# The second half of a router moved among gated products and expert steps, and one product carried across the image border

## The diff under test

VectorE's `router` is cut into four functions. `router_first` (12 steps, up to the gap between the two largest logits) stays where it was; then come two gated products, `router_second` (4 steps), and the other two gated products. `router_share` and `router_combine` run at steps 1 and 4 of expert chunk 3. The LayerNorm sums, the guesses and `scale_rows` of that chunk move to other steps: `ln_sum` 0 and 1 from step 1 to steps 2 and 3, the guess with the second of them, `scale_rows` 0 and 1 from steps 4 and 5 to 6 and 7, the second guess from step 6 to 7. On ScalarE the squares of group 1 go from step 1 to step 2, `ln_high` 0 from step 6 to 7 and `ln_high` 1 from step 7 to behind the last Gelu. On TensorE the centring of token group 3 goes from step 3 to step 4, and the last second product of image m runs after step 1 of the next pass's chunk 0; VectorE's addition of it runs at step 2 there.

```diff
 # ScalarE, end of body
-                hidden(m, 3, {1: when(c, lambda: ln_square(c.n * 2, 0, first)),
+                hidden(m, 3, {1: when(c, lambda: ln_square(c.n * 2, 0, [0])),
+                              2: when(c, lambda: ln_square(c.n * 2, 0, [1])),
                               4: when(c, lambda: ln_square(c.n * 2, 0, [2])),
                               5: when(c, lambda: ln_square(c.n * 2, 0, [3])),
-                              6: when(c, lambda: ln_high(c.n * 2, [0])),
-                              7: when(c, lambda: ln_high(c.n * 2, [1]))})
+                              7: when(c, lambda: ln_high(c.n * 2, [0]))})
+                if c is not None:
+                    ln_high(c.n * 2, [1])
                 if a is not None:
                     turn_weights(a)
 # VectorE
-            def router(a):
+            def router_first(a):
...
                 step(v.tensor_tensor(gap, m2, m1, ALU.subtract))
+
+            def router_second(a):
...
                 step(v.tensor_tensor(oh2[:], lg2[:], bc(m2, E), ALU.is_equal))
                 step(v.tensor_tensor(oh2[:], oh2[:], order, ALU.mult))
                 step(v.tensor_reduce(k2, oh2[:], AX.X, ALU.max))
                 step(v.tensor_tensor(oh2[:], oh2[:], bc(k2, E), ALU.is_equal))
 
+            def router_share(a):
...
                 dve.wait_ge(r_weights, a.n * 2 + 2)
                 for oh, weight in ((oh1, r1), (oh2, r2)):
                     step(v.scalar_tensor_tensor(out=oh[:], in0=oh[:], scalar=CS, in1=bc(weight, E), op0=ALU.mult,
                                                 op1=ALU.mult))
+
+            def router_combine(a):
...
                 step(v.tensor_tensor(lg[:], oh1[:], oh2[:], ALU.add))
...
-            def body(c, a, m):
+            def body(c, a, m, left):
...
-                between = {1: when(a, lambda: scale_rows(a, 2)), 2: when(a, lambda: scale_rows(a, 3))}
+                between = {1: when(a, lambda: scale_rows(a, 2)),
+                           2: lambda: (add_experts(left, NCK - 1), when(a, scale_rows, a, 3)())}
...
                 if a is not None:
-                    router(a)
+                    router_first(a)
                 if c is not None:
                     L = c.n * 2
-                    for ck in range(NCK):
-                        gated(c, ck)
-
-                experts(m, 3, {1: when(c, lambda: (ln_sum(L, 0), ln_sum(L, 1), guess_root(c, 0))),
-                               4: when(c, scale_rows, c, 0),
-                               5: when(c, lambda: (scale_rows(c, 1), ln_sum(L, 2))),
-                               6: when(c, lambda: (ln_sum(L, 3), guess_root(c, 1)))})
-                add_experts(m, 3)
-
-            pipeline(body)
+                    gated(c, 0)
+                    gated(c, 1)
+                if a is not None:
+                    router_second(a)
+                if c is not None:
+                    gated(c, 2)
+                    gated(c, 3)
+                if c is None and a is not None:
+                    router_share(a)
+                    router_combine(a)
+                experts(m, 3, {1: when(a, router_share, a), 2: lambda: ln_sum(L, 0),
+                               3: lambda: (ln_sum(L, 1), guess_root(c, 0)), 4: when(a, router_combine, a),
+                               5: lambda: ln_sum(L, 2), 6: lambda: (scale_rows(c, 0), ln_sum(L, 3)),
+                               7: lambda: (scale_rows(c, 1), guess_root(c, 1))} if c is not None else {})
+
+            pipeline_late(body)
+            add_experts(image(B - 1), NCK - 1)
 # TensorE
                     if h == 1 and p > 0:
                         second(m, ck, p - 1)
                     elif h == 1 and before is not None:
-                        second(m, before, NP - 1)
+                        second(*before, NP - 1)
...
-                experts(m, 0, between)
+                experts(m, 0, between, before=(left, NCK - 1) if left is not None else None)
...
                 experts(m, 3, {1: centre_first,
-                               3: when(c, lambda: centre_tokens(*into1, last, x1_ready, c.n * NCK, None, 0)),
+                               3: when(c, lambda: centre_tokens(*into1, [2], x1_ready, c.n * NCK, None, 0)),
+                               4: when(c, lambda: centre_tokens(*into1, [3], x1_ready, c.n * NCK, None, 0)),
                                6: when(a, turn_weights, a)})
-                finish(m, 3)
```

More of the change, by code:

```diff
@@ L74 @@
 R_GAP = 12
+R_SECOND = 16
+R_SHARE = 18
 R_CHAIN = 20
@@ L113, in pipeline, with pipeline_late @@
         body(image(it + 1), image(it), image(it - 1))
+def pipeline_late(body):
+    for it in range(-1, B + 1):
+        body(image(it + 1), image(it), image(it - 1), image(it - 2))
 def wait(eng, sem, value):
@@ L921, in gated @@
                                        in1=gate_sb[ck % 2][:], op0=ALU.mult, op1=ALU.mult).then_inc(conv_gated, 1)
-            def router(a):
+            m1, k1, m2, gap, r1, k2, r2 = (top[:, i, :] for i in range(7))
+            order = desc_sb.unsqueeze(1).to_broadcast([TL, NT, E])
+            def router_first(a):
                 step = Chain(dve, r_chain, a.n * R_CHAIN)
-                m1, k1, m2, gap, r1, k2, r2 = (top[:, i, :] for i in range(7))
                 flat = "p t e -> p (t e)"
-                order = desc_sb.unsqueeze(1).to_broadcast([TL, NT, E])
                 for h in range(2):
@@ L944, in router @@
                 step(v.tensor_tensor(gap, m2, m1, ALU.subtract))
+            def router_second(a):
+                step = Chain(dve, r_chain, a.n * R_CHAIN)
+                step.k = R_GAP
                 step(v.tensor_tensor(oh2[:], lg2[:], bc(m2, E), ALU.is_equal))
@@ L948, in router @@
                 step(v.tensor_tensor(oh2[:], oh2[:], bc(k2, E), ALU.is_equal))
+            def router_share(a):
+                step = Chain(dve, r_chain, a.n * R_CHAIN)
+                step.k = R_SECOND
                 dve.wait_ge(r_weights, a.n * 2 + 2)
@@ L953, in router @@
                                                 op1=ALU.mult))
+            def router_combine(a):
+                step = Chain(dve, r_chain, a.n * R_CHAIN)
+                step.k = R_SHARE
                 step(v.tensor_tensor(lg[:], oh1[:], oh2[:], ALU.add))
@@ L1292, in first @@
                     o = h * HALF + ck * CK
-                    if ck > 0 or j >= 2:
-                        pe.wait_ge(h_act, (m.n * NCK + ck) * 2 * NP + j - 1)
+                    wait(pe, h_act, (m.n * NCK + ck) * 2 * NP + j - 1)
                     for part in range(2):
@@ L1310, in experts @@
                         first(j + 1)
-                    if ck > 0 or j >= 2:
-                        pe.wait_ge(hg_ready, (m.n * NCK + ck) * 2 * NP + j - 1)
+                    wait(pe, hg_ready, (m.n * NCK + ck) * 2 * NP + j - 1)
                     if ck == 0 and j == 0:
@@ L1354, in body @@
                 experts(m, 1, {3: when(a, context, a), 5: when(a, fold_query, a), 7: when(a, fold_out, a)})
-                experts(m, 2, {3: when(a, attention_out, a, first), 5: when(a, attention_out, a, last)}, before=1)
+                experts(m, 2, {3: when(a, attention_out, a, first), 5: when(a, attention_out, a, last)}, before=(m, 1))
                 if a is not None:
@@ L1410, in body @@
                 experts(m, 3, {1: centre_first,
-                               3: when(c, lambda: centre_tokens(*into1, last, x1_ready, c.n * NCK, None, 0)),
+                               3: when(c, lambda: centre_tokens(*into1, [2], x1_ready, c.n * NCK, None, 0)),
+                               4: when(c, lambda: centre_tokens(*into1, [3], x1_ready, c.n * NCK, None, 0)),
                                6: when(a, turn_weights, a)})
-                finish(m, 3)
                 if a is None and c is not None:
                     pe.wait_ge(w_ready, 1)
-            pipeline(body)
+            pipeline_late(body)
+            finish(image(B - 1), NCK - 1)
 def kernel(x, L0_conv_weight, L0_conv_A_w, L0_conv_se_w1, L0_conv_se_w2, L1_attn_W_qkv, L1_attn_W_out, L1_attn_b_out,
```

## The program it belongs to

```python
x = x + conv3x3(gn(x), w) * sigmoid(conv3x3(relu(conv3x3(gn(x), se_w1)), se_w2))
t = to_tokens(x)
t = t + attention(layernorm(t))            # 4 heads of 32, softmax over the tokens of k
u = layernorm(t)
probs = softmax(u @ router_w.T)            # 8 experts, top 2, weights normalised to 1
out = t
for e in range(8):
    out = out + combine[:, e:e+1] * (gelu(u @ w1[e] + b1[e]) @ w2[e] + b2[e])
```

## Where the time went without the edit

| what | value |
|---|---|
| median of three runs | 786.51 us |
| the profiled execution: its own time, its span | 786.21 us, 784.4 us |
| busy over the span: TensorE (PE) | 663.3 us, 85% |
| VectorE (DVE) | 500.4 us, 64% |
| ScalarE (ACT) | 422.3 us, 54% |
| GpSimd (POOL) | 242.9 us, 31% |
| stretch 382 to 401 us (19.00 us): PE, DVE, ACT busy | 14.73, 14.38, 11.78 us |
| stretch 401 to 413 us (12.00 us): PE, DVE, ACT busy | 11.42, 9.35, 8.43 us |
| granted TensorE clock in both stretches | 1.00 |
| one `ln_high` (ACT, `split_tok`<-`xln`), mean | 634 ns |
| one `ln_low` (POOL, `split_tok`<-`xln`,`split_tok`), mean | 1249 ns |

### Profiler output for the unedited kernel

The page is one execution under the profiler, slowest core; times in us unless marked ns, Lnnn a source line. Parts: engine busy times, 40 slices in busy tenths (PEclk is TensorE's granted clock), DMA queues, the critical chain, the costliest instruction groups (busy, mean ns, idle before and its releaser), DMA issues.

```text
span 784.4 us, 17364 instructions
## 1 busy us (share of the span) xinstructions
PE 663.3 (85%) x7032; PEld 405.9 (52%) x7032; DVE 500.4 (64%) x1178; ACT 422.3 (54%) x761; POOL 242.9 (31%) x382
## 2 busy tenths in 40 slices
PE   0666797799889997899889997999889988994795
PEld 0444565465556565556556555656546555553342
DVE  6655346775678567866677576865777567355653
ACT  1233463665476656565566546566556547554442
POOL 1133433332350524243252325152343235122000
PEclk9985699899999999999999999999999999996698
DMA  6450205020501214120510232120511000100011
GB/s 180 89 127 1 45 6 126 1 41 6 120 11 43 44 37 96 42 45 3 130 29 15 46 78 53 42 46 7 125 42 29 18 7 2 42 2 1 15 28 41
DMA packets 6511, 36.48 MB, mean 47 GB/s; under 512 B 1248, under 2 KB 1824, under 8 KB 5536
## 3 DMA queue, kind: packets, MB, share of 16 engines
q1 hardware_dynamic: 5152, 28.96, 16.6%
q0 software_dynamic: 1280, 6.42, 3.5%
HBM read 21.19 MB, written 6.42 MB: 35 GB/s over the span
## 4 chain that ended last, share of the span: by engine, by line
PE 59%; DVE 16%; ACT 13%; issue 4%; POOL 4%; DMA 2%; SPq 0%; DVEq 0%; ACTq 0%; POOLq 0%
PE pz L1297 9%; PE py L1281 6%; PE pc L1281 5%; PE pt L1156 5%; PE pc L1110 4%; PE pc L1144 4%; PE pt L1071 4%; ACT split L565 4%; ACT hid L607 3%; PE pb L1207 2%; PE pc L1318 2%; ACT L607 2%; PE pt L1247 2%; PE pb L1318 2%; DVE ss L830 2%
## 5 line engine op out<-in xcount | busy, mean ns | idle before, releaser
L607 ACT ACTIVATE hid<-pz 128x392 f32<-128x392 f32 x256 | 122.7, 503 | 71.4 <-PE pz L1297 69.1
L1297 PE MATMUL pz<-split,w 128*128 128x392 f16 x512 | 129.7, 340 | 23.2 <-ACT hid L607 14.7
L457 POOL TENSOR_TENSOR split_tok<-xln,split_tok 98x512 f16<-98x512 f32 x64 | 78.3, 1249 | 125.1 <-ACT split_tok L556 125.1
L980 DVE TENSOR_TENSOR hg<-pb,hid 128x392 f32<-128x392 f32 x128 | 72.1, 564 | 41.2 <-PE pb L1318 25.0
L980 DVE TENSOR_TENSOR hg<-pc,hid 128x392 f32<-128x392 f32 x128 | 71.9, 561 | 36.0 <-ACT hid L607 23.7
L438 POOL TENSOR_TENSOR xp<-xf,xp 64x784 f16<-64x784 f32 x30 | 48.1, 1634 | 146.2 <-ACT xp L514 146.2
L1297 PEld LDWEIGHTS pz<-split,w 128*128 128x128 f16 x512 | 35.6, 99 | 86.6 <-ACT hid L607 53.0
L575 ACT ACTIVATE expk<-pt 98x512 f32<-98x512 f32 x64 | 37.4, 596 | 54.8 <-PE pt L1156 54.8
L450 POOL TENSOR_TENSOR res<-res,cg 128x392 f32<-128x392 f32 x32 | 31.5, 1016 | 110.5 <-DVE cg L920 110.5
L1281 PE MATMUL pc<-hg,all 128*64 128x392 f32 x256 | 56.7, 522 | 9.0 <-DVE hg L980 9.0
L835 DVE TENSOR_TENSOR xln<-xc,root 98x504 f32<-98x504 f32 x64 | 48.8, 798 | 18.9 <-POOL root L477 18.6
(11 more groups left out here) (213 smaller groups left out, 1236.8 us busy)
## 6 DMA issues: line engine op xcount, KB each, us to landing
xf<-in_x SPq DMA_DIRECT2D x14, 784.0 KB, 8.2
res<-in_x SPq DMA_DIRECT2D x16, 392.0 KB, 11.4
out_y<-t POOLq DMA_DIRECT2D x16, 392.0 KB, 4.3
xs<-xp SPq DMA_DIRECT2D x8, 420.5 KB, 3.9
xs<-xp SPq DMA_DIRECT2D x8, 413.2 KB, 5.4
zsh<-zt SPq DMA_DIRECT2D x72, 12.7 KB
all<-in_pack SPq DMA_DIRECT2D x1, 907.5 KB, 10.0
xf<-in_x SPq DMA_DIRECT2D x2, 448.0 KB, 6.1
```

What stands on the lines that cost most here:

```text
L457: g.tensor_tensor(split_tok[:, t, C:P], xln[:, t, :], split_tok[:, t, 0:C], ALU.subtract).then_inc(done, 1)
L607: s.activation(hid[j % 4][:], pz[j % 2][:, 0:CK], ACT.Gelu, scale=1.0 / (TS * WS)).then_inc(h_act, 1)
L980: v.tensor_tensor(hg[j % 4][:], pw[j % 2][:, 0:CK], hid[j % 4][:], ALU.mult).then_inc(hg_ready, 1)
L1297: last = mm(pz[h][:, 0:CK], w1_16[:, part, p, :], split2[m.par][:, o:o + CK], start=(part == 0), stop=(part == 1))
```

## On the chip

Change in run time: +0.56%.

The kernel after takes 791.28 us (median of 8 runs, 790.98 to 793.09), the kernel before in the same comparison 787.37 us: a ratio of 1.0056, with a 95% interval of 1.004 to 1.0072. It is slower by about 4 us.

The account below looks back on a forecast made before the run. No engine was taken as full at the end of a pass; a chain of waits through VectorE and ScalarE bounds it. The sum was 786.5 - 6.6 (borders) - 1.4 (ends) = 778.5 us, range 770 to 788 us.

Parts of the forecast that it names:

- 6.6 us gained at the six full borders: Between passes: an estimated 1.1 us gained at each of six full borders, taken off 786.5 us.
- 1.4 us at the ends of the run: At the ends of the run: a gain estimated at 1 to 2 us, entered in the sum as 1.4 us.
- Gated products earlier, table load hidden, first Gelu 2.5 us earlier: End of pass: last gated product near 385.6 us, 1.28 us table load under the convolution, first Gelu near 385.5, not 388.02.
- The last multiplication of chunk 3 ends 1.6 us earlier: VectorE, chunk 3: 2.5 us earlier start, moved router pieces of about 2.4 us partly in 2.7 us idle; end 1.6 earlier.
- The scaling of group 2 stays near its old time: GpSimd: low part of group 1 puts 0.63 + 1.25 us before the refinement, eating 1.6 us; scaling stays near 403.5 us.
- TensorE's lead: Border: scaling of group 2 unchanged, but TensorE arrives with more work behind it; estimated 1.1 us gained per full border.
- A slower outcome: Borders: scaling 0.9 us late at each of six, 792 us; slower by over 0.2% in general had chance 0.21.
- VectorE's added pieces at their full length: Chunk 3, cause of the slower case: the moved router pieces cost their full 2.4 us, with none hidden in idle time.

## Looking back

### Why the prediction was wrong

The main cause of the slower time is the path to the scaling of token group 2: scaling 1 on VectorE (`scale_rows` of token group 1), high part 1 on ScalarE (`ln_high`), low part 1 (`ln_low`) and then the second refinement on GpSimd (`root_rows`). The change moved scaling 1 and high part 1 so late that low part 1 stands between the second guess and its refinement, which starts 1.4 us after the guess in place of 0.1, and so late that scaling 1 runs into low part 0 and takes 1.57 us in place of 0.67. A full border, from the last step of the first router part to the key maxima that close chunk 0, grows by this from 32.85 us (34.19 in one of the six of before) to 34.11 to 34.34. With scaling 1 and high part 1 alone put back ahead, and all other parts of the change kept, the kernel took 785.61 us, a ratio of 0.9967 to before in place of 1.0056.

The forecast was 6.6 us gained at the six full borders and 1.4 us at the ends of the run. In the profiled executions (spans of 784.4 us before and 789.6 us after) the six borders became 6.6 us longer, so it is the border that failed. All the rest together became 1.4 us shorter, as forecast, but by luck: its largest part, 1.64 us, stands in a stretch in which nothing was moved and the granted clock differed.

Point by point:

- Gated products earlier, table load hidden, first Gelu 2.5 us earlier: right for the Gelu, which starts 2.58 us earlier. The last gated product ends 1.69 us earlier in place of 2.9, as two router steps meet GpSimd's residual additions and take 1.05 and 1.12 us in place of 0.43.
- The last multiplication of chunk 3 ends 1.6 us earlier: this step failed. It ends 0.44 us earlier (19.84 against 20.28 us behind the start of the last step of the first router part). The sum was built from durations of instructions that had run without the other engine beside them. After the change `router_combine` stands beside the first refinement, which takes 0.71 us longer (4.50 against 3.80 us from the first guess to scaling 0), and scaling 1 beside low part 0, 0.9 us longer: 1.6 us together, more than the 1.16 us that are missing. With low part 0 cut to one token column of eight, scaling 1 fell to 0.72 us, the last multiplication ended 1.3 us earlier than before the change, and the kernel came to a ratio of 0.9966. That the first refinement loses its share is read from the trace; no run isolates it.
- The scaling of group 2 stays near its old time because low part 1 eats the 1.6 us: the mechanism was right and the balance wrong. Low part 1 did come in front of the refinement, but the second guess ended no earlier than before (19.23 against 19.20 us), so nothing was there to pay for it. The refinement started 1.36 us later and the scaling came 1.14 us later. The sum was also not right in itself: 1.88 us more (0.63 + 1.25) against 1.6 us gained leaves the scaling 0.28 us late, near 403.9 us on the time of the trace before and not near 403.5 (403.62 before).
- TensorE's lead is worth 1.1 us a border: failed too; no measured number stood behind this term. From the scaling of group 2 to the key maxima it takes 9.80 us before (10.14 in the one border where the clock fell) and 9.92 to 10.14 after. VectorE has to do that stretch in order, with the carried addition now inside it; with the product put back to the end of the pass it took 9.56 and 9.57 us in the two borders with the higher granted clock (0.95). Even with scaling 1 and high part 1 put back ahead, the borders took 33.09 to 33.11 us, not less than the 32.85 us of before. TensorE's half clock is not the main reason: in that kernel, borders with and without a fall took 33.10 and 33.09 us, and with low part 0 cut short and the order as after 33.25 and 33.24 us.
- A slower outcome had been priced at 792 us, close to what came, but for another cause, VectorE's added pieces at their full length, and its 0.9 us a border does not follow from its own terms: 1.88 us more, less the 0.1 us (2.5 - 2.4) that would then be left of the gain, is 1.8 us. That the number came near is luck. What counted was which GpSimd instruction the pieces ran beside, and the order on GpSimd.
- The product carried over the border is not what made the kernel slower: with it put back to the end of the pass the ratio was 1.0073 (1.0045 to 1.0101), and the scaling of group 2 stayed at 24.2 us. Two of the borders became 0.36 us shorter than with it carried over, the other four 0.2 to 0.4 us longer.

Not foreseen: the first key maxima come 0.97 us later after the change (72.88 against 71.91 us). The trace shows one step of the first image's second guess at 1.13 us in place of 0.17 beside GpSimd's low parts; no run isolates this.

### What to carry to other kernels

When work is moved on VectorE, look up what GpSimd will be doing at the new place; two operations that each had a fixed duration may not have it side by side, and a shift of 0.2 us can decide whether 0.8 us is lost. When an engine runs several chains in program order, find the one that the next stage waits for, and keep work of the other chains (here a low part that comes late) from standing in front of it. A hole that the change closes on one engine is a gain only if no other chain through the same border becomes longer.

### What the runs showed of the hardware

VectorE operations with both inputs in SBUF took longer while GpSimd worked on SBUF data: router steps of 0.43 us took 1.05 and 1.12, a scaling of 0.67 took 1.57; in the last pass, where no residual addition runs, the same router steps took 0.42 and 0.43 us. Multiplications with an input in PSUM took their usual 0.56 us in the middle of a residual addition. A second input in SBUF is not needed for it: with scaling 1 and high part 1 put back ahead, a step of the second guess with one input of 98x16 int32 in SBUF took 1.08 us in place of 0.17 beside low part 1. The Trainium skill, in "SBUF — State Buffer", section "Who interferes with whom", says that a VectorE instruction with two SBUF inputs contends with a GpSimd instruction that reads SBUF, as its second input comes through the interface that both share. The traces agree for the router steps and the scaling, and the run with the residual additions cut short shows it: the two router steps fell to 0.41 and 0.43 us. The same section says that it is the order of issue that decides who is blocked. Here too: GpSimd's refinement step took 0.65 us in place of 0.22 beside `router_combine`.

Such a wait stands in the profile as busy time of the engine that waits, not as idle time: 15.8 us more on VectorE and 11.3 us more on GpSimd with the same instructions. A mean over a line hides it where only six more of 64 calls collide (0.883 us after against 0.798 before for the scalings); the timeline shows it. The sum of the busy time does not tell what it costs: with scaling 1 and high part 1 put back ahead VectorE was busy for 516.6 us and GpSimd for 253.8 us, as after, and the kernel was no longer slower than before.

TensorE's granted clock fell to its lower level (1.2 of 2.4 GHz) in every full border after the change and in one before it. In the border shown of after, TensorE had stood idle for 2.21 us up to 400.41 us, and the clock was at the lower level (granted 0.50) from 401.40 to 408.20 us. What a fall costs depends on what waits. In the one border of before it went with 1.34 us: there the scaling of group 2 stood behind a multiplication that came late with TensorE's products. With scaling 1 and high part 1 put back ahead it cost nothing, as VectorE was waiting for GpSimd anyway. With the product put back to the end of the pass, borders with a granted clock of 0.90 took 34.35 to 34.61 us and those with 0.95 took 33.75 us.
